# Layer 1 Q and K of an audio tower made once for all heads, laid out by transfers through DRAM scratch

### Which function is being tuned?

```python
def _L0_tok_ref(x, kernel, bias):       # conv over 9 positions, scale by the window's norm, tanh, relu
    ...

def _L1_attn_ref(x, qkv_w, qkv_b, out_w, out_b):
    b, s, d = x.shape                   # 32, 367, 128
    h, c = 8, 16
    qkv = (x @ qkv_w.T + qkv_b).reshape(b, s, h, 3, c)
    q, k, v = qkv[..., 0, :], qkv[..., 1, :], qkv[..., 2, :]
    scores = jnp.einsum('bshc,bthc->bhst', q, k) / jnp.sqrt(c)
    attn = jax.nn.softmax(scores, axis=-1)
    ctx = jnp.einsum('bhst,bthc->bshc', attn, v).reshape(b, s, d)
    return ctx @ out_w.T + out_b

def reference(x, ...):
    h = _L0_tok_ref(x, ...)
    h = h + _L0_attn_ref(_layernorm(h), ...)    # one head, 128 channels
    h = h + _L0_ffn_ref(_layernorm(h), ...)     # gelu MLP, the core's expert
    h = h + _L1_attn_ref(_layernorm(h), ...)
    return h + _L1_ffn_ref(_layernorm(h), ...)  # 8 experts, top 2
```

### What does the change do?

The host no longer lays out the Q and K weights by pairs of heads: they take 2 x 128 columns in place of 8 x 128. Per batch, Q and K of all heads come from two groups of three matmuls (24 matmuls before, 6 after); ScalarE writes the high part of each and VectorE the low part. SyncE saves these four tiles to a scratch tensor in DRAM (190 KB each) and loads them back with six transfers of the same size into tiles of 16 partitions per block, one head beside the other; a score matmul then contracts 65 rows. The maxima of all heads are turned with three transposes in place of twelve, negated into one small tile, and moved by one transfer into row 48 of Q, where four additions were before. GpSimd no longer works on Q; it clears the Q tile before each batch. At the beginning, transfers are issued on two queues (SyncE and ScalarE), the split of the weights into high and low parts is divided between ScalarE and GpSimd and, for the first part, VectorE, and three matmuls on zeros are run ahead of the first real one. The order lists of all engines are new.

The diff, cut to its core (the other differences are new order lists, buffer names and counts of semaphores):

```diff
-SPLIT = [("k1", 512), ("e1", 512), ("qk", 8 * D), ("w1", E1 * H1)]
-COLS = [("bk1", 4), ("be1", 4), ("bk2", 2), ("ln_g", 1), ("ln_b", 1), ("attn_b", 1), ("qkb", 8), ("b1", 16),
-        ("qneg", 1), ("kneg", 1)]
+SPLIT = [("k1", 512), ("e1", 512), ("qk", 2 * D), ("w1", E1 * H1)]
+COLS = [("bk1", 4), ("be1", 4), ("bk2", 2), ("ln_g", 1), ("ln_b", 1), ("attn_b", 1), ("qkb", 2), ("b1", 16)]
...
+QROWS = 4 * HD + 1
+MAXROW = 3 * HD
...
+    "sync": """
+        a2.x b0.save_q b0.save_k b0.load a3.x b1.save_q b1.save_k b1.load b0.max b1.max c0.store b2.save_q
+        b2.save_k b2.load b3.save_q b3.save_k b3.load b2.max b3.max c1.store c2.store c3.store
+    """.split(),
...
     "tensor": """
...
-        a1.fc1_2 a1.fc1_3 a1.fc2 a1.fc2/1 b0.turn1 a1.fc2/2 a1.fc2/3 b0.qk0 a1.last b0.qk0/k b0.qk1 b0.qk1/k
-        b0.qk2 b0.qk2/k b0.qk3 b0.qk3/k b0.values b1.turn1 b1.qk0 b1.qk0/k b0.s0 b0.s0/1 b0.s1 b0.s1/1 b0.s2
...
+        a1.fc1_2 a1.fc1_3 a1.fc2 a1.fc2/1 a1.fc2/2 a1.fc2/3 b0.turn1 a1.last b0.q b0.k b1.turn1 b1.q b1.k
+        b0.values b0.s0 b0.s0/1 b0.s1 b0.s1/1 b0.s2 b0.s2/1 b0.s3 b0.s3/1 b0.s4 b0.s4/1 b0.s5 b0.s5/1 b0.s6
+        b0.s6/1 b0.s7 b0.s7/1 b0.s8 b0.s8/1 b0.s9 b0.s9/1 b0.s10 b0.s10/1 b0.s11 b0.s11/1 b0.maxT b1.values
+        b1.s0 b1.s0/1 b1.s1 b1.s1/1 b0.st0 b0.st0/1 b0.st0/2 b1.s2 b1.s2/1 b1.s3 b0.st1 b0.st1/1 b1.s3/1
...
+    scratch = nc.dram_tensor("qk_scratch", (NB, 2, 2, NH * HD, NT), F32, kind="Internal").ap()
...
-            l.KZ = buf("KZ", [128, NH, NT], F32R)
+            l.Q, l.K = buf("Q", [128, NH, NT], F32R), buf("K", [128, NH, NT], F32R)
             l.V = buf("V", [TP, CH, NH, 32])
-            l.M = buf("M", [TP, CH, NH, 64])
+            l.MT = buf("MT", [NH, NT], F32R)
...
-            load_x(0)
-            sp.dma_start(W[:, 0:W_FIRST], weights[:, 0:W_FIRST]).then_inc(first_loaded.sem, 16)
-            sp.dma_start(C[:, :], cols).then_inc(small_loaded.sem, 16)
-            sp.dma_start(ROW[:, :], rows).then_inc(small_loaded.sem, 16)
-            load_x(1)
+            def sp_a(b):
+                if b >= LANES:
+                    yield "a.x"
+                    load_x(b, 0)
+                    load_x(b, 1)
+            def sp_b(b):
+                l, n = ab_of(b)
+                for i, name in enumerate(("q", "k")):
+                    yield f"b.save_{name}"
+                    for tile, ready, half in ((l.QKH, l.qk_hi, 0), (l.QKL, l.qk_lo, 1)):
+                        sp.wait_ge(ready.sem, ready.at(n, i + 1))
+                        sp.dma_start(scratch[b, i, half], tile[:, i, :].bitcast(F32)).then_inc(l.qk_saved.sem, 16)
+                yield "b.load"
+                sp.wait_ge(l.presets.sem, l.presets.through(n))
+                sp.wait_ge(l.qk_saved.sem, l.qk_saved.through(n))
+                for i, tile, halves in ((0, l.Q, (0, 0, 1)), (1, l.K, (0, 1, 0))):
+                    for block, half in enumerate(halves):
+                        sp.dma_start(tile[HD * block:HD * block + HD, :, :].bitcast(F32),
+                                     scratch[b, i, half].rearrange("(h d) t -> d h t", h=NH)).then_inc(l.qk_in.sem, 16)
+                yield "b.max"
+                sp.wait_ge(l.max_out.sem, l.max_out.through(n))
+                sp.dma_start(l.Q[MAXROW:MAXROW + 1, :, :].bitcast(F32), l.MT[:, :].bitcast(F32)).then_inc(l.max_in.sem, 16)
+            def sp_c(b):
+                yield "c.store"
+                store(b)
+            load_x(0, 0)
             sp.dma_start(WS[:, 0:S_FIRST], split_w[:, 0:S_FIRST]).then_inc(hid_loaded.sem, 16)
+            load_x(1, 0)
+            load_x(1, 1)
             sp.dma_start(W[:, W_FIRST:W_A], weights[:, W_FIRST:W_A]).then_inc(loaded.sem, 16)
             sp.dma_start(FW[:, :], ffw).then_inc(ffw_loaded.sem, 16)
             sp.dma_start(WS[:, S_FIRST:], split_w[:, S_FIRST:]).then_inc(split_loaded.sem, 16)
             sp.dma_start(W[:, W_A:], weights[:, W_A:]).then_inc(rest_loaded.sem, 16)
-            load_x(2)
-            load_x(3)
-            for b in range(NB):
-                store(b)
+            run_streams(ORDER["sync"], sp_a, sp_b, sp_c)
...
+            def split_low(name, signal, src, hi, lo, width):
+                for at in range(0, width, SPLIT_COLS):
+                    yield f"{name}/{at // SPLIT_COLS}"
+                    g.wait_ge(signal.sem, 1)
+                    to = at + SPLIT_COLS
+                    g.tensor_tensor(lo[:, at:to], src[:, at:to], hi[:, at:to], ALU.subtract).then_inc(signal.sem, 1)
             def pool_c(b):
-                (l, n), (k, m) = ab_of(b), c_of(b)
                 if b == 0:
-                    yield "c.split_w1"
-                    split("w1", w1_split)
+                    yield from split_low("c.split_fc1", f1_split, FW[:, 0:H0], F1H, F1L, H0)
+                    lo, hi = S_AT["qk"]
+                    yield from split_low("c.split_qk", qk_split, WS[:, lo:hi], WH[:, lo:hi], WL[:, lo:hi], hi - lo)
+                    lo, hi = S_AT["w1"]
+                    yield from split_low("c.split_w1", w1_split, WS[:, lo:hi], WH[:, lo:hi], WL[:, lo:hi], hi - lo)
...
             def pool_b(b):
                 l, n = ab_of(b)
+                yield "b.presets"
                 if n == 0:
-                    yield "b.presets"
-                    g.memset(l.KZ[:, :, :].bitcast(F32), 0.0).then_inc(l.presets.sem, 1)
+                    g.memset(l.K[:, :, :].bitcast(F32), 1.0)
                     g.memset(l.V[:, :, :, HD + 1:32], 0.0)
                     g.memset(l.V[:, :, :, HD:HD + 1], 1.0)
-                    g.memset(l.M[:, :, :, :], 0.0).then_inc(l.presets.sem, 1)
-                if b == 0:
-                    yield "b.split_qk"
-                    split("qk", qk_split)
+                    g.memset(l.MX[:, :, :], 0.0)
+                else:
+                    g.wait_ge(l.st_mm.sem, l.st_mm.before(n))
+                g.memset(l.Q[:, :, :].bitcast(F32), 0.0).then_inc(l.presets.sem, 1)
                 yield from power_b(l, n, 1)
-                for p in range(4):
-                    yield f"b.qk{p}"
-                    at = 2 * (p % 2)
-                    g.wait_ge(l.qk_full.sem, l.qk_full.at(n, 2 * p + 1))
-                    gate(2 * p)
-                    g.tensor_scalar(l.QKR[:, at, :], l.QKR[:, at, :], col("qneg"), 0.0, ALU.mult,
-                                    ALU.add).then_inc(l.q_out.sem, 1)
-                    g.wait_ge(l.q_out.sem, l.q_out.at(n, 2 * p + 1))
-                    g.tensor_tensor(l.Q[:, p, :], l.QKR[:, at, :], l.QKF[:, at, :], ALU.add).then_inc(l.q_out.sem, 1)
                 yield from power_b(l, n, 2)
             g.memset(GATE[:, :], 0.0)
+            g.memset(ONE[:, :], 1.0).then_inc(zeros_set.sem, 1)
...
+            def warm(count):
+                for _ in range(count):
+                    pe.matmul(PC[0:TP, 0, 0:NT], CBs[0][:, 0, 0:TP], CBs[0][:, :, 0:TP], start=True, stop=True)
             def pe_a(b):
                 l, n = ab_of(b)
+                if b == 0:
+                    yield "a.warm"
+                    pe.wait_ge(zeros_set.sem, 2)
+                    warm(WARM)
...
-                    yield f"b.qk{p}"
-                    if p == 0:
-                        pe.wait_ge(qk_split.sem, 2)
-                        pe.wait_ge(rest_loaded.sem, 16)
-                        pe.wait_ge(l.xb_out.sem, l.xb_out.at(n, 1))
-                        pe.wait_ge(l.xb_lo.sem, l.xb_lo.through(n))
-                    for i in (2 * p, 2 * p + 1):
-                        if i % 2 == 1:
-                            yield f"b.qk{p}/k"
-                        if i >= 3:
-                            pe.wait_ge(l.qk_full.sem, l.qk_full.at(n, i - 2))
-                        mm3(l.P[:, (1 + i) % 3, 0:NT], ws("qk", i), (l.XHb[:, :], l.XLb[:, :])).then_inc(l.qk_mm.sem, 1)
+                for i, name in enumerate(("q", "k")):
+                    yield f"b.{name}"
+                    if i == 0:
+                        if n == 0:
+                            pe.wait_ge(qk_split.sem, qk_split.per)
+                            pe.wait_ge(rest_loaded.sem, 16)
+                        pe.wait_ge(l.xb_out.sem, l.xb_out.through(n))
+                    mm3(l.P[:, 1 + i, 0:NT], ws("qk", i), (l.XHb[:, :], l.XLb[:, :])).then_inc(l.qk_mm.sem, 1)
                 yield "b.values"
-                pe.wait_ge(l.qk_full.sem, l.qk_full.at(n, 6))
                 for c in range(CH):
                     mm = pe.matmul(tm(0, l.P)[:, c, :], chunk(l.XFb, c), w("v"), start=True, stop=True)
                 mm.then_inc(l.v_mm.sem, 1)
...
                             yield f"b.s{s}/1"
                         h, c = divmod(u, CH)
                         if u == 0:
-                            pe.wait_ge(l.presets.sem, 2)
-                            pe.wait_ge(l.qk_full.sem, l.qk_full.through(n))
+                            pe.wait_ge(l.qk_in.sem, l.qk_in.through(n))
+                            pe.wait_ge(l.qk_lo.sem, l.qk_lo.through(n))
```

(117 more changed lines are left out.)

274 lines of the change are left out of this document (120 added, 154 removed).

### Where does the old version spend its time?

The page is one execution under the profiler, slowest core; times in us unless marked ns, Lnnn a source line. Parts: engine busy times, 40 slices in busy tenths (PEclk is TensorE's granted clock), DMA queues, the critical chain, the costliest instruction groups (busy, mean ns, idle before and its releaser), DMA issues.

```text
span 346.3 us, 5322 instructions; the slowest of 8 cores (342.2 to 346.3 us)
## 1 busy us (share of the span) xinstructions
PE 311.2 (90%) x1964; PEld 251.9 (73%) x1964; DVE 216.1 (62%) x637; ACT 185.3 (54%) x387; POOL 79.9 (23%) x106
## 2 busy tenths in 40 slices
...
DMA packets 3330, 7.57 MB, mean 22 GB/s; under 512 B 428, under 2 KB 2408, under 8 KB 3048
## 3 DMA queue, kind: packets, MB, share of 16 engines
...
## 4 chain that ended last, share of the span: by engine, by line
PE 62%; DVE 20%; ACT 8%; DMA 2%; issue 2%; POOL 2%; SPq 1%; DVEq 0%; ACTq 0%
PE PC L991 7%; PE P L865 5%; PE P L904 5%; PE P L740 5%; PE P L888 5%; DVE MX L1352 4%; PE P L679 4%; ACT ET L1110 3%; PE P L681 3%; PE P L680 3%; PE P L750 3%; PE P L991 3%; DMA WS<-in_split_w 2%; PE P L778 2%; DVE KZ L1336 2%
## 5 line engine op out<-in xcount | busy, mean ns | idle before, releaser
L1352 DVE TENSOR_REDUCE MX<-P 124x1 f32<-124x367 f32 x96 | 44.5, 528 | 3.4 <-PE P L865 3.1
L1110 ACT ACTIVATE ET<-P 124x372 f32<-124x372 f32 (+1 forms) x96 | 39.7, 496 | 6.6 <-PE P L904 5.3
L991 PE MATMUL PC<-W,G 128*124 128x128 f32 x288 | 37.4, 273 | 0.3 <-ACT G L1139 0.3
L991 PEld LDWEIGHTS PC<-W,G 128*124 128x124 f32 x288 | 35.9, 186 | 2.0 <-ACT G L1139 1.1
L1139 ACT ACTIVATE G<-PC,C 128x372 f32<-128x372 f32 x48 | 26.8, 574 | 17.3 <-PE PC L681 17.2
L904 PE MATMUL P<-Q,KZ 128*124 128x372 f32 (+1 forms) x96 | 32.5, 394 | 2.4 <-DVE Q L1363 1.3
L865 PE MATMUL P<-KZ,Q 128*124 128x372 f32 x96 | 32.5, 412 | 0.4 <-DVE MX L1352 0.3
L605 POOL TENSOR_TENSOR smA<-smA,POWER 124x3 f32<-124x3 f32 (+1 forms) x12 | 12.2, 1021 | 83.3 <-DVE smA L1259 58.2
L639 POOL TENSOR_TENSOR smB<-smB,POWER 124x3 f32<-124x3 f32 x8 | 7.2, 896 | 97.1 <-DVE smB L1168 97.1
L904 PEld LDWEIGHTS P<-Q,KZ 128*124 128x124 f32 (+1 forms) x96 | 16.5, 182 | 16.4 <-ACT ET L1110 10.1
L1441 DVE SCALAR_TENSOR_TENSOR HC<-PC,CB,HC 124x128 f32<-124x128 f32 x72 | 20.8, 344 | 12.0 <-PE PC L991 11.7
...
## 6 DMA issues: line engine op xcount, KB each, us to landing
...
XX<-in_x SPq DMA_DIRECT2D x8, 95.5 KB, 4.5
...
WS<-in_split_w SPq DMA_DIRECT2D x1, 512.0 KB, 8.1
...
```

What stands on the lines that cost most here:

```text
L991: mm = pe.matmul(tm((e + 1) % 2, k.PC)[:, c, :], chunk(k.G1[:, (2 * e + j) % 4, :], c), w("w2", 2 * e + j), start=(j == 0), stop=(j == 1))
L1110: s.activation(l.ET[0:rows, h % ET_HEADS, k, :], l.P[0:rows, st_bank(i), 0:NT], ACT.Exp, scale=FACTOR).then_inc(l.exp1.sem, 1)
L1352: v.tensor_reduce(l.MX[:, u // CH, u % CH:u % CH + 1], l.P[0:TP, (1 + u) % 3, 0:L], AX.X, ALU.max)\
```

### How fast was the old version?

| | |
|---|---|
| time before, median of 3 runs | 348.15 us (347.85 to 348.55) |
| the profiled execution | 348.05 us, span of its slowest core 346.3 us |
| spans of the 8 cores | 342.2 to 346.3 us |
| granted TensorE clock, mean of each core | 0.965 to 0.988 of full |
| busy: TensorE matmul (PE) | 311.2 us, 90% of the span |
| TensorE weight load (PEld) | 251.9 us, 73% |
| VectorE (DVE) | 216.1 us, 62% |
| ScalarE (ACT) | 185.3 us, 54% |
| GpSimd (POOL) | 79.9 us, 23% |
| chain that ended last | PE 62%, DVE 20%, ACT 8%, DMA 2%, issue 2%, POOL 2% |
| DMA | 7.57 MB, nearly all in the first tenth of the span |

### What did the forecast say?

TensorE was taken to bound most of the span (PE busy 90%), with chains bounding the first pair of batches. The sum was 348 - 8 - 5.5 - 2 + 1, about 334 us, range 325 to 343 us.

### Did it help?

Run time went up by 6.9%.

| | before | changed |
|---|---|---|
| time, median | 348.0 us (346.58 to 348.55, 4 runs) | 372.15 us (371.73 to 372.76, 4 runs) |
| ratio, 95% interval | | 1.0688 (1.0657 to 1.0719) |
| spans of the 8 cores, profiled run | 342.2 to 346.3 us | 358.8 to 370.4 us |
| granted clock by core | 0.965 to 0.988 | 0.875 to 0.905 |
| busy: PE / DVE / ACT / POOL | 311.2 / 216.1 / 185.3 / 79.9 us | 314.4 / 196.1 / 163.7 / 54.8 us |

A forecast was written before the change was run, and what follows sets the result against it.

The forecast's parts named there:

- The round trip takes 10 to 13 us: First pair, Q and K through DRAM: four saves, six loads take 10 to 13 us; scores still begin about 90 us.
- Batch 1's scores fill the wait for the maxima: First pair's score stretch: batch 1's score steps fill the wait for the maxima's transfer, about 4 us earlier there.
- TensorE's saving counts in full in the second pair: Second pair of batches, TensorE nearly full: the whole saving, about 3.9 us per batch, should count, about 8 us.
- The beginning gains about 2 us: At the start: the 512 KB of the first split weights is issued about 2.5 us earlier, worth about 2 us.
- Clearing Q and queue waits cost 1 us: Clearing Q on GpSimd and waits in queues may cost 1 us, added to the forecast time.
- The strongest way to end slower: Both pairs: two-way transfers over 25 us, exposed waits some 12 us each, time about 356 us; chance of slower 0.07.

### Why was the prediction wrong?

The main cause: Q and K of each batch go out to DRAM and back between their making and the first score, and TensorE waits for them in both pairs of batches. With the loads taken off the path the kernel went from 372 us (ratio 1.0688 to the kernel before) to 353 us (1.0153). The loads back are slow by their layout, each writing 16 partitions with the heads side by side: with the same bytes written to 128 partitions they went from 126 to 283 GB/s, and the kernel to 361 us (1.0379). 348 us was forecast to become 334, the range ending at 343.

- *The round trip takes 10 to 13 us and hides where the making of Q and K took its time anyway, so the first score stays near 90 us.* This is the step that failed. It took its price from a 95.5 KB transfer that landed in 4.5 us at the beginning. Measured, from the last low part to the first score: 17.6 us, 5.9 of them for the saves and most of the rest for six loads of 186 KB (5.1 to 8.4 us each to landing, since they overlap and the 16 DMA engines were at 0.98). The first score moved from 90.1 to 99.4 us on the slowest core, and in the second pair from 14.0 to 20.3 us behind its first Q matmul; over the eight cores that distance grew by 5.5 to 8.1 us in the first pair and by 3.1 to 6.3 in the second.
- *Batch 1's scores fill the wait for the maxima, about 4 us earlier there.* Missed: batch 1's saves stood in the same queue behind batch 0's loads (10.67 us), its loads took 8.92 us more, and its first scores stand ahead of batch 0's transposed ones in TensorE's fixed list. TensorE waited 2.0 us for them in the first pair and 4.0 us in the second. Transfers of two batches shared one set of engines, and the sum counted only one batch's. With the loads off the path, the first score came 15.4 us ahead of the first transposed one, against 16.6 before on the median core: about 1 us earlier and not 4, at the half clock.
- *TensorE's saving counts in full in the second pair, about 8 us.* Missed in size. With the waits gone, the second pair took 60.0 us from its first Q matmul to its transposes for the experts, against 64.3 before: 4.3 us less. None of that came between the first Q matmul and the first score, where 18 of a batch's 27 saved matmuls were: that part took 15.0 us against 14.0 (and 12.5 against 12.5 in the first pair). In the scores VectorE's maxima (532 ns each) set the pace, so only part of what TensorE saves there counts: with 18 scores per batch made twice and the transposes repeated, 15.6 us of work by the forecast's price, the median core took 5.6 us more.
- *The beginning gains about 2 us.* This held: batch 0's first Q matmul came at 75.8 us on the median core, against 78.2. Single cores spread widely (74.3 to 78.7 us), and the slowest came 1.2 us later than before.
- *Clearing Q and queue waits cost 1 us.* Another loss had not been seen. From batch 0's transposes for the experts to batch 2's first Q matmul it took 89.7 to 90.1 us on six cores and 95 on two, against 86.6 on all eight before, and 90 also with the waits gone. Of that, 86.4 us in place of 84.5 lie ahead of batch 2's first transposes, at a clock of about 1.00. In that stretch TensorE idles 1.43 us for batch 3's first norm and 1.73 us for batch 2's, which it did not before. That this comes from the new lists is argued, not tested. Behind the second pair's transposes for the experts, too, the median core took 58.7 us against 56.8.
- *The strongest way to end slower was both two-way transfers being long, since loads write only 16 partitions, with 356 us.* The direction and the reason were right; it got a chance of 0.07 and was mis-sized. The trip took 17.6 us and not over 25, but the exposed waits cost 18.6 us in all, for the second batch's queueing adds to each, and the savings set against them were smaller.

The half clock from about 84 to 128 us on the slowest core (TensorE at 1.2 GHz; it fell in an idle stretch of 5.57 us and stayed through one of 7.84) is not what the time hangs on. With TensorE kept busy on zeros through the waits and the scores, the mean clock of that stretch rose from 0.50 to 0.81 on that core (0.88 before the change) and the time did not move (ratio 1.0671 against 1.0688, so at most some 2 us). Fillers in the waits alone show less, since the clock only fell later (mean 0.62, ratio 1.0677). The Trainium skill, page "TensorE: Matmul & The Clock Gate", section "Part 1: The HAM clock gate (the "warmup" mystery)", says that a gate sets the clock by how busy the engine has been lately. The trace agrees at the idle stretches; that the clock also fell behind scores interleaved with work on zeros, with no idle stretch of over 0.9 us in the 15 us ahead of it, is seen here and not explained.

Open: with the loads off the path the kernel is still 5.3 us slower than before by its slowest core, and 1.9 us by its median one (346.0 against 344.1). What makes up the 1.9 us, with the new lists and the half clock of the first pair on one side and the savings on the other, was not separated. The rest is the spread between cores. In the runs compared, the slowest core ended at 349.8 to 353.1 us with a mean clock of 0.89 to 0.91, where typical ones had 345 us and 0.925. The profiled execution of that kernel, a longer one, shows where such a core loses: a half clock comes back behind the first pair's scores, while TensorE is busy. Core 0 (355.0 us), then core 7 (345.4 us):

```profile
136.00:153.00 17.00, 16.17 (x75) 12.31 (x76) 6.46 (x20) 6.34 (x16) 3.96 (x5) 0.50 0.01 1
```

```profile
136.00:153.00 17.00, 16.06 (x126) 13.46 (x126) 11.01 (x46) 10.22 (x24) 1.71 (x2) 0.97 0.00 1
```

The changed kernel has such cores too (core 0: 0.50 from 145 to 160 us). What brings the clock of single cores down was not tested.
